# Edge softmax of a graph network on one core: the three bf16 casts of the gathered rows on ScalarE, between VectorE's two subtractions

### Which function is being tuned?

```python
w_m = (efeat @ W_msg + b_msg).reshape(E, in_f, -1)
w_a = (efeat @ W_attn + b_attn).reshape(E, in_f, -1)
h_src = feat[src][:, :, None]          # the gathered rows
e1 = w_m * h_src
e2 = w_a * h_src
seg_max = segment_max(e2, dst)
ex = exp(e2 - seg_max[dst])
denom = segment_sum(ex, dst)
attn = ex / denom[dst]
ft = segment_sum(e1 * attn, dst)
return ft.sum(axis=1)
```

### Which lines change?

The three casts leave DVE's `split` and are made by ACT in a new function `cast`; the two subtractions stay on DVE in `rest`. The first cast stands in ACT's even step behind the copy of xT. In the odd step the first subtraction stands at the head of DVE's step and the second behind e1 (L1368); ACT's second and third cast stand ahead of its copy of xT. GpSimd's gather now waits until the first subtraction has read xg, no longer for the whole split.

```diff
@@ -612,7 +612,7 @@
                     return
                 pool.wait_ge(xidx_made, nth(i, c) + 1)
                 if later(i, c, 2):
-                    pool.wait_ge(split_done, 5 * nth(i, c))
+                    pool.wait_ge(split_done, 5 * nth(i, c) - 3)
                 pool.nop(nofuse=True)
                 for k in range(2 * SUB):
                     pool.indirect_dma_start(xg[:, k, :], None, x,
@@ -722,7 +722,12 @@
                     if later(i, c - 2, 1):
                         act.wait_ge(rat_done, 2 * i + c - 2)
                     act.activation(inv[:, :, :], lnd[:, :, :], ACT.Exp, scale=-1.0).then_inc(inv_done, 1)
+                if c % 2:
+                    cast(i, c + 1, 1)
+                    cast(i, c + 1, 2)
                 copy_xT(i, c + 1)
+                if c % 2 == 0:
+                    cast(i, c + 2, 0)
                 if inside(i, c, TILES):
                     act.wait_ge(w_done, n + 1)
                     if later(i, c, 2):
@@ -734,6 +739,20 @@
                     act.wait_ge(r_done, 2 * n + 2)
                     act.activation(body(dd[b]), body(dd[b]), ACT.Exp, scale=-1.0).then_inc(c_done, 1)
 
+            def cast(i, c, a):
+
+                if not inside(i, c, TILES):
+                    return
+                if a == 0:
+                    act.wait_ge(x_gathered, 32 * SUB * (nth(i, c) + 1))
+                    if later(i, c, 1):
+                        act.wait_ge(xT_ps, 2 * i + c)
+                    whole = xg
+                else:
+                    act.wait_ge(split_done, 5 * nth(i, c) + 2 * a)
+                    whole = xr[a - 1]
+                act.activation(xp[:, :, a, :], whole[:, :, :], ACT.Copy).then_inc(split_done, 1)
+
             def copy_xidx(i, c):
 
                 if not inside(i, c, TILES):
@@ -754,6 +773,8 @@
             act.wait_ge(src_in, 16)
             copy_xidx(0, 0)
             copy_xidx(0, 2)
+            for a in range(PARTS):
+                cast(0, 0, a)
             copy_xT(0, 0)
             act.wait_ge(k_idx, 1)
             softmax_steps(act, step)
@@ -1322,31 +1343,20 @@
             dve.wait_ge(w_bias, WEIGHTS_MADE)
             dve.wait_ge(tables_out, 64)
 
-            def split(i, c):
+            def rest(i, c, a):
 
                 if not inside(i, c, TILES):
                     return
-                n = nth(i, c)
-                part = lambda a: xp[:, :, a, :]
-                dve.wait_ge(x_gathered, 32 * SUB * (n + 1))
-                if later(i, c, 1):
-                    dve.wait_ge(xT_ps, 2 * i + c)
-                dve.tensor_copy(part(0), xg[:, :, :]).then_inc(split_done, 1)
-                dve.wait_ge(split_done, 5 * n + 1)
-                dve.tensor_tensor(xr[0][:, :, :], xg[:, :, :], part(0), ALU.subtract).then_inc(split_done, 1)
-                dve.wait_ge(split_done, 5 * n + 2)
-                dve.tensor_copy(part(1), xr[0][:, :, :]).then_inc(split_done, 1)
-                dve.wait_ge(split_done, 5 * n + 3)
-                dve.tensor_tensor(xr[1][:, :, :], xr[0][:, :, :], part(1), ALU.subtract).then_inc(split_done, 1)
-                dve.wait_ge(split_done, 5 * n + 4)
-                dve.tensor_copy(part(2), xr[1][:, :, :]).then_inc(split_done, 1)
+                whole = xg if a == 0 else xr[0]
+                dve.wait_ge(split_done, 5 * nth(i, c) + 2 * a + 1)
+                dve.tensor_tensor(xr[a][:, :, :], whole[:, :, :], xp[:, :, a, :], ALU.subtract).then_inc(split_done, 1)
 
             def step(i, c):
                 n = 2 * i + c
                 b = c % 2
                 e2p = ps[0][:, :].rearrange("p (h e) -> p h e", h=CH)
                 if c % 2:
-                    split(i, c + 1)
+                    rest(i, c + 1, 0)
                 if inside(i, c, TILES):
 
                     dve.wait_ge(h_sb, n + 1)
@@ -1366,6 +1376,8 @@
                     dve.tensor_tensor(ww[:, :, :], e2p, mx[b][:, :, 0:ET], ALU.subtract).then_inc(w_done, 1)
                     dve.wait_ge(wm_ps, n + 1)
                     dve.tensor_tensor(flat(e1[b]), ps[1][:, :], flat(hS), ALU.mult).then_inc(e1_done, 1)
+                if c % 2:
+                    rest(i, c + 1, 1)
                 if inside(i, c - 1, TILES):
 
                     m = n - 1
@@ -1391,7 +1403,8 @@
                     dve.wait_ge(num_done, m + 1)
                     dve.scalar_tensor_tensor(rat[b], body(num[b]), 1.0, inv, ALU.mult, ALU.mult).then_inc(rat_done, 1)
 
-            split(0, 0)
+            rest(0, 0, 0)
+            rest(0, 0, 1)
             softmax_steps(dve, step)
 
             def both(body):
```

### Where does the old version spend its time?

One profiled execution on the slowest core, in us unless ns is written; L12 is line 12 of the kernel. 1 busy time (PEld: TensorE's weight loads), 2 busy tenths in 40 slices (PEclk: granted clock), 3 DMA queues, 4 the chain that ended last, 5 costly groups with the idle time before them and its releaser, 6 DMA issues. The chain is left out here.

```text
span 5096.4 us, 56261 instructions
## 1 busy us (share of the span) xinstructions
PE 3252.5 (64%) x12357; PEld 2401.0 (47%) x12357; DVE 3549.0 (70%) x6121; ACT 1656.8 (33%) x4258; POOL 3150.0 (62%) x2763
## 2 busy tenths in 40 slices
PE   4999999999805444435999344463444447777686
PEld 2444444444404444434888333443444326777532
DVE  5999999999966555534888455643556765555688
ACT  2665556566513111102444211121111231222144
POOL 3677777777615888887888777707776007777000
PEclk9999999999997555557999666685566655565798
DMA  3111111111033334332221100031000220000022
GB/s 94 46 43 43 42 43 46 40 46 43 24 102 71 62 56 62 58 47 42 58 55 46 20 7 7 7 91 24 7 7 6 72 80 7 7 7 7 8 74 57
DMA packets 373579, 211.64 MB, mean 42 GB/s; under 512 B 105770, under 2 KB 343662, under 8 KB 373442
## 3 DMA queue, kind: packets, MB, share of 16 engines
q1 hardware_dynamic: 254162, 190.55, 13.1%
q0 software_dynamic: 119296, 19.68, 6.6%
HBM read 151.70 MB, written 58.34 MB: 41 GB/s over the span
## 5 line engine op out<-in xcount | busy, mean ns | idle before, releaser
L669 POOL DMA_INDIRECT extra<-x_t,srci x784 | 764.7, 975 | 503.8 <-issue 490.9
L1116 PE MATMUL ps<-arena 128*128 128x128 f32 x2976 | 658.7, 411 | 639.0 <-DVE arena L1554 584.3
L1116 PEld LDWEIGHTS ps<-arena 128*128 128x128 f32 x2976 | 613.3, 314 | 674.1 <-issue 667.1
L1021 PE MATMUL ps<-edge_in,wl 17*128 17x512 f32 x784 | 702.0, 1073 | 15.2 <-DVE arena L1366 12.6
L656 POOL DMA_INDIRECT sums<-cmb,sidx x392 | 610.8, 1558 | 135.9 <-issue 119.7
L618 POOL DMA_INDIRECT xg<-in_x,xidx x392 | 465.6, 1188 | 254.3 <-DVE xp L1342 135.3
L605 POOL DMA_INDIRECT ft_t<-fts,fidx x392 | 507.5, 1295 | 144.1 <-issue 118.3
L1554 DVE TENSOR_TENSOR arena<-jmask,ps 128x1024 f32<-128x1024 f32 (+1 forms) x186 | 227.0, 1220 | 496.1 <-ACT ps L859 489.4
L1571 DVE TENSOR_TENSOR arena<-arena,ps 128x128 f32 x1488 | 426.1, 286 | 182.0 <-DVE arena L1571 23.7
L1059 PE MATMUL ps<-arena 128*128 128x128 f32 x992 | 214.2, 404 | 491.5 <-DVE arena L1443 491.5
L669 POOL DMA_INDIRECT extra<-h_t,srci x392 | 369.9, 944 | 244.1 <-issue 244.1
(11 more groups left out here) (200 smaller groups left out, 5974.4 us busy)
## 6 DMA issues: line engine op xcount, KB each, us to landing
edge_in<-far_row SPq DMA_DIRECT2D x98, 256.0 KB
ain<-in_src_row SPq DMA_DIRECT2D x56, 448.0 KB, 3.7
sums<-zero SPq DMA_DIRECT2D x132, 144.0 KB, 3.0
arena<-rel_t SPq DMA_DIRECT2D x63, 256.0 KB, 3.8
x_t<-yout SPq DMA_DIRECT2D x28, 448.0 KB, 3.3
xin<-x_t SPq DMA_DIRECT2D x28, 448.0 KB, 4.4
extra<-x_t,srci POOLq DMA_INDIRECT x784, 2.3
ain<-x_t SPq DMA_DIRECT2D x28, 448.0 KB, 4.8
```

Source lines behind the costliest of these rows:

```text
L669: pool.indirect_dma_start(dy[:, t, :], None, table, bass.IndirectOffsetOnAxis(ap=srci[:, t:t + 1], axis=0)).then_inc(d_gathered[n % QUEUE] ...
L1021: last = pe.matmul(ps[k][:, h * ET:(h + 1) * ET], wl[:, (k * CH + h) * P:(k * CH + h + 1) * P], eft[b][:, :], start=True, stop=True)
L1116: last = pe.matmul(slot_sums(k, n)[:, j * P:(j + 1) * P], oneh[b][:, j * P:(j + 1) * P], placed[b][:, j * P:(j + 1) * P], start=True, stop ...
```

### How fast was the old version?

| | |
|---|---|
| median of 3 runs | 5094.04 us (5092.83 to 5098.86) |
| the profiled execution, its own time | 5098.19 us |
| its span in the trace | 5096.4 us |
| busy over the span: DVE, PE, POOL, ACT | 3549.0, 3252.5, 3150.0, 1656.8 us |
| of 200 us of the edge softmax (1000 to 1200): DVE, PE, POOL, ACT | 194.94, 180.67, 147.41, 118.62 us |
| TensorE clock granted there | 1.00 |

### Faster or slower?

The edit cost 1.7% of the run time.

The changed kernel takes 5181.88 us (median of 8 runs, 5178.74 to 5186.48); the kernel before took 5095.51 us in the same series (8 runs, 5092.11 to 5099.89). The ratio is 1.017, with a 95% interval of 1.0159 to 1.0181: 86.4 us slower.

The account below looks back on a forecast made before the run. DVE held the edge softmax loop before; after the change PE's late, in-order work would leave DVE idle 2.8 us a turn. 48 turns at 1.72 us more make 83 us, so 5177 us, between 5155 and 5195.

Parts of the forecast that it names:

- DVE held the loop before and gains 0.9 us a turn: Edge softmax: DVE runs without a gap, 27.03 us a turn; 1.31 us of split becomes some 0.4 us of subtractions.
- PE's transpose of the parts slips to 6.85 us after the odd tile's first product: Edge softmax, PE: transpose awaits the third cast; even tile's L1354 can start at 15.7 instead of 12.86 us.
- ACT, held at the third cast, is in time all the same: Edge softmax, ACT: despite the hold, its exponentials and hS are done by about 13.2 us, in time.
- The cast on ACT at 0.26 us: Edge softmax, ACT: length of the third cast, estimated at 0.26 us from DVE's small operations.
- The turn of 28.75 us: Edge softmax: a turn of two tiles becomes 28.75 us, 1.72 more, with DVE idle for 2.8 us.
- the count of 48 turns: Edge softmax: 48 odd steps prepare a new pair, each costing 1.72 us, 83 us in all.
- The strongest way to the other side: Edge softmax: even tile's logits early despite late transpose, DVE keeps 0.9 us a turn, about 5050 us; chance of faster 0.04.

### Why was the prediction right?

The main cause of the 86.4 us by which the changed kernel is slower is the place of the second subtraction, behind the odd tile's first products and scans and no longer ahead of them, and not the engine of the casts. The last bf16 part of the next pair's rows was finished 6.84 us after the odd tile's first product (attention logits times the gathered rows) had started; before it was 0.09 us. PE, which runs its program in order, stood at the transpose of those parts for 4.54 us a turn (1.83 before), with 3.6 us of sums of an older tile that were ready to run, the matmuls that spread the rows (1.0 us) and those of the edge features (7.2 us) behind it; the even tile's logits, made by the first half of these, came late, and DVE, which before had waited for them only at the first two tiles, waited 2.68 us a turn. Against that stood 0.9 us a turn that DVE saved by giving up the casts.

- **That DVE held the loop before and gains 0.9 us a turn** from giving up the casts: right. The two subtractions cost 0.20 us each where nothing next to them waits for them, 0.4 us against 1.31 us of the whole split. With the casts on ACT and PE's transpose put behind the sums, so that DVE never waited, the turn was 26.13 us, 0.90 us under the 27.03 of before, and the kernel took 5047.16 us against 5088.56 us before on that chip.
- **That PE's transpose of the parts slips to 6.85 us after the odd tile's first product, and the even tile's first product, which waits for the logits, to 15.7 us:** right; 6.89 and 15.82 us were measured. With the second subtraction alone moved 2.47 us earlier, the even tile's product came 2.49 us earlier and the kernel took 5063.98 us. With the split taken apart in the same way but every cast left on DVE the kernel took 5202.33 us, so the loss needs no ACT at all. That PE works in order is what this rests on: with PE's transpose put behind 3.6 us of sums that it doesn't need, DVE's 2.68 us were gone. The Trainium skill, "PSUM — Partial Sum Buffer", section "Engine vs sequencer instructions", states that matmuls start and complete in program order. The trace agrees: PE was idle for 4.54 us ahead of the transpose, and the sums behind it, whose last input was done 7.0 us before the transpose started, ran only after it.
- **That ACT, held at the third cast, is in time all the same:** right. Its copy of the spread rows, which DVE multiplies the logits with, was done 13.06 us after the odd tile's product (13.2 forecast), 2.76 us before DVE started on it; and in the kernel with PE's order changed ACT was held 5.10 us just as long, at no cost.
- **The cast on ACT at 0.26 us:** slightly short; it took 0.29 to 0.31 us. The Trainium skill, "ScalarE: Activation LUTs", section "What ACT_TABLE_LOAD costs", gives 186 ns + 0.833 ns per element for an activation with immediate scale and bias. For 128 elements that makes an estimate of 293 ns, and the trace agrees, with 290 to 310 ns.
- **The turn of 28.75 us, 1.72 more than before, and the count of 48 turns:** two small errors that offset each other in part. The turn was 28.94 us, 1.91 more: 15.82 us instead of 15.7 for the odd tile and 13.12 instead of 13.06 for the even one. From the second odd tile's first product to the last odd tile's (111.50 to 1380.00 us before, 108.68 to 1467.95 after) there are 47 turns, in which the changed kernel lost 90.8 us; but it had come to the first of them 2.8 us sooner, in a start-up in which DVE waited for PE before the change too (6.20 and 4.19 us ahead of the first two tiles). Its gather for the second pair could begin 1.37 us earlier there (65.76 us, 67.13 before), behind the first subtraction and not behind the whole split, and ACT, whose program waits for that gather ahead of its copy of tile 1's turned rows, made this copy at 77.15 us instead of 80.31. That leaves about the 87.9 us by which the stage ended later, 86.4 us in the medians; 48 x 1.72 = 83 us was forecast.
- **The strongest way to the other side**, the even tile's logits ready early in spite of the late transpose and about 5050 us, did not come about with this order of PE's program. With PE's transpose behind the sums they were early, and the kernel took 5047.16 us.

### What carries over to other kernels?

Before work is taken off a full engine, look at when its last result is needed and by which queue: an engine that runs in order and is nearly full (PE, 90% busy here) passes a late input on together with everything that stands behind the waiting instruction. If an input must come late, put work that doesn't need it ahead of the instruction that waits; here that alone turned a loss of 86.4 us into a gain of 41.4 us, each against the kernel before in its own series. When a chain of small operations is dealt out between two engines, each hand-over has to fall where the other engine is free: too close and the first waits for the second's long operations (1.39 us a turn, and 5114.88 us against 5088.56 before, with both subtractions at the head of DVE's odd step), too far and the consumer starves (2.68 us a turn).

### What did the runs show of the hardware?

Small DVE operations cost more in a chain than alone: where the next operation waits for its result, a cast or subtraction of 128 elements per partition moved the next start by 0.25 to 0.33 us; where it does not, a subtraction of 0.28 us moved it by 0.20 us, and a cast of 0.23 us by 0.14 us. About two thirds of the cost of the old split were the five operations, the rest their waits for each other, an estimate from the same rows: five operations at the unchained price (0.20 us for a subtraction, 0.14 us for the last cast) would be 0.82 of 1.31 us. Put right behind the two scans, the subtraction cost DVE less still: the next large operation, which reads what the scans wrote, started 3.95 us after the tile's first product there, against 3.94 us with nothing in between. The subtraction started 0.08 us ahead of the recorded end of the scans and ran where that operation waited for them anyway.
